# A gated cross-attention layer: both roots of the normalisation from the variance, small loads first at the border, the mask moved from the mapped keys to the values and ones, mapped keys emptied by two engines

## The diff under test

- Normalisation: the mean square of the normalised row is var / (var + eps), so both factors are powers of -1/2 of expressions in the variance, and GpSimd computes them in one instruction of two columns. The normalised row y and its square are no longer made: h comes from x1 minus the mean, the root enters with the row's quantisation scale, and ScalarE writes the base row as scale times x1 plus bias.
- The maximum of the products is taken over 1,024 columns at a time, not 512.
- At the border the biases and the first tiles are loaded ahead of the gate weights and of that batch's stores, and the bias is scaled behind the values of its batch. Six, not four, gate-value pairs use the first two pairs of banks, ahead of the last batch's attention rows.
- Mask: mapped keys are no longer masked; the values, the value bias and the ones are, the latter two by GpSimd for each batch. ScalarE empties the lower half of the mapped keys, VectorE the upper.

The diff, cut to its core:

```diff
 
-                first = (2, 4, 2, 4, 6)[n] if n < 5 else (2, 4, 6)[(n - 2) % 3]
+                first = (2, 4)[n % 2] if n < 6 else (6, 2, 4)[n % 3]
                 return bank[first], bank[first + 1]
...
-                    def load_first_half():
-
-                        load_gate_value(0)
+                    def load_first():
+
                         sp.wait_ge(qmap_mm, NG * NP)
                         for dst, n in ((bo_bc, "L0_xattn_bo"), (wn_bc, "L0_ffn_w_norm")):
                             sp.dma_start(dst, a[n].partition_broadcast(P)).then_inc(bias_ld, 16)
                         for t in range(2):
                             load_tile(t)
+                        load_gate_value(0)
 
...
                                 load_weight("o", wo_ld)
+                            if b == B - 3:
+                                load_first()
...
-                            if b == B - 3:
-                                load_first_half()
...
-                    pool.memset(vones[:, :, HD + NH * HD:VROW], 1.0).then_inc(zeroed, 1)
                     pool.memset(minus_half[:], -0.5).then_inc(zeroed, 1)
                     pool.memset(carried[:], 0.0).then_inc(zeroed, 1)
 
-                    def mask_column(g, r):
-                        b = g * GB + r
-                        if isinstance(g, int) and g == 0 and r == 0:
+                    def mask_of(b, n):
+
+                        return maskT[:, :, b:b + 1].to_broadcast((P, NT, n))
+
+                    def masked_bias_and_ones(b):
+
+                        if b == 0:
                             pool.wait_ge(setup_lo, START_DONE)
-                        if not (isinstance(g, int) and g == 0 and r < 2):
-                            pool.wait_ge(kmap_ok, (b - 1) * 2 * NT)
-                        pool.tensor_copy(mask_cur[:, r % 2, :], maskT[:, :, bass.ds(b, 1)].rearrange("p t o -> p (t o)")
-                                         ).then_inc(mask_ok, 1)
+                            pool.wait_ge(bv_ld, 16 * BV_LOADS)
+                        else:
+                            pool.wait_ge(v_ok, b * NT)
+                        pool.tensor_tensor(bv_masked[:], bv_bc[:].rearrange("p (o h) -> p o h", o=1).to_broadcast((P, NT, H)),
+                                           mask_of(b, H), ALU.mult).then_inc(bv_ok, 1)
+                        if b:
+                            pool.wait_ge(kv_mm, b)
+                        pool.tensor_copy(vones[:, :, 0:HD], mask_of(b, HD)).then_inc(ones_ok, 1)
+                        pool.tensor_copy(vones[:, :, HD + NH * HD:VROW], mask_of(b, HD)).then_inc(ones_ok, 1)
 
                     def rstd(g):
                         pool.wait_ge(ln_step, g * (GB + 2) + GB + 2)
                         pool.tensor_tensor(x_rstd[0:SQ, 1, :], x_rstd[0:SQ, 0, :], minus_half[0:SQ, :], ALU.pow
                                            ).then_inc(rstd_ok, 1)
 
...
 
-                    def power(t, k):
-
-                        pool.wait_ge(ln, t * LN_STEPS + 4 + 2 * k)
-                        pool.tensor_tensor(rs[:, k, 1:2], rs[:, k, 0:1], minus_half[:, 0:1], ALU.pow).then_inc(pow_ok, 1)
+                    def front(t):
+
+                        powers(t)
+                        if t + 1 < NTILE:
+                            lo_part(t + 1)
+                            x_part(t + 1)
+
+                    def powers(t):
+
+                        pool.wait_ge(ln, t * LN_STEPS + 5)
+                        pool.tensor_tensor(rs[:, 1, 0:2], rs[:, 0, 0:2], minus_half[:, 0:2], ALU.pow).then_inc(pow_ok, 1)
+
+                    def group(g, mode):
...
+                    def kmap_lower_out(b, j):
+
+                        act.wait_ge(kmap_mm, 2 * b + 1 + j // 2)
+                        nc.scalar.activation(kmap_half(b, j, 0), kmap_banks(j, 0), ACT.Relu).then_inc(kmap_lower, 1)
...
-                    def square(t):
-
-                        act.wait_ge(ln, t * LN_STEPS + 5)
-                        nc.scalar.activation(hround, y, ACT.Square, accum_out=rs[:, 1, 2:3]).then_inc(sq_ok, 1)
+                    def base_row(t):
+
+                        act.wait_ge(line_ok, t + 1)
+                        nc.scalar.activation(base[:, t % UN, :], x1, ACT.Identity, scale=line[:, 0:1], bias=line[:, 1:2]
+                                             ).then_inc(base_ok, 1)
...
+                            for j in range(NT - 1):
+                                kmap_lower_out(b, j)
                             if opening:
+                                kmap_lower_out(b, NT - 1)
...
-                    def kmap_out(b, r, j, half):
-
-                        n = TT[j][1]
-                        nc.vector.tensor_scalar(
-                            kmap[0:n, kmap_tile(b, j), half * 512:(half + 1) * 512].rearrange("p (k f) -> p k f", k=2),
-                            m_banks[0:n, 2 * half:2 * half + 2, j % 2 * KC * FD:(j % 2 + 1) * KC * FD], 0.0, mask_cur[0:n, r % 2, j:j + 1],
-                            ALU.max, ALU.mult).then_inc(kmap_ok, 1)
+                    def kmap_upper_out(b, j):
+
+                        nc.vector.tensor_scalar(kmap_half(b, j, 1), kmap_banks(j, 1), 0.0, None, ALU.max).then_inc(kmap_upper, 1)
 
                     def ternary(g, mode, r):
...
                         dve.wait_ge(xb_ok, t + 1)
+                        if t:
+                            dve.wait_ge(base_ok, t)
                         link(nc.vector.scalar_tensor_tensor(x1, wo_bank(t)[:], gates[:, 2:3], xb, ALU.mult, ALU.add))
                         link(nc.vector.bn_stats(bn[:], x1))
                         link(nc.vector.bn_aggr(mv[:], bn[:]))
                         link(nc.vector.tensor_scalar(rs[:, 0, 0:1], mv[:, 1:2], EPS, None, ALU.add), False)
-                        dve.wait_ge(pow_ok, 2 * t + 1)
-                        link(nc.vector.tensor_scalar(y, x1, mv[:, 0:1], rs[:, 0, 1:2], ALU.subtract, ALU.mult), False)
-
-                    def mean_square(t):
-
-                        dve.wait_ge(sq_ok, t + 1)
-                        link(nc.vector.tensor_scalar(rs[:, 1, 0:1], rs[:, 1, 2:3], 1.0 / H, EPS, ALU.mult, ALU.add), False)
-                        nc.vector.scalar_tensor_tensor(base[:, t % UN, :], y, gates[:, 3:4], x1, ALU.mult, ALU.add).then_inc(base_ok, 1)
+                        link(nc.vector.tensor_scalar(rs[:, 0, 1:2], mv[:, 1:2], 1.0 + EPS, EPS * EPS, ALU.mult, ALU.add), False)
+
+                    def scales(t):
+
+                        dve.wait_ge(pow_ok, t + 1)
+                        nc.vector.tensor_scalar(line[:, 0:1], rs[:, 1, 0:1], gates[:, 3:4], 1.0, ALU.mult, ALU.add)
+                        nc.vector.tensor_scalar(line[:, 1:2], rs[:, 1, 0:1], mv[:, 0:1], minus_gate[:, 0:1], ALU.mult, ALU.mult
+                                                ).then_inc(line_ok, 1)
 
                     def weighted(t):
 
-                        dve.wait_ge(pow_ok, 2 * t + 2)
-                        link(nc.vector.scalar_tensor_tensor(h, y, rs[:, 1, 1:2], wn_bc, ALU.mult, ALU.mult))
+                        link(nc.vector.scalar_tensor_tensor(h, x1, mv[:, 0:1], wn_bc, ALU.subtract, ALU.mult))
                         link(nc.vector.tensor_reduce(hs[:, 0:1], h, AX_X, ALU.max, apply_absolute_value=True), False)
 
                     def rounded(t):
 
-                        dve.wait_ge(ln, t * LN_STEPS + 8)
-                        link(nc.vector.tensor_scalar(hs[:, 1:2], hs[:, 0:1], EPS, None, ALU.max))
+                        dve.wait_ge(ln, t * LN_STEPS + 7)
+                        link(nc.vector.tensor_scalar(hs[:, 1:2], hs[:, 0:1], rs[:, 1, 1:2], EPS, ALU.mult, ALU.max))
...
+                        dve.wait_ge(hs_ok, t + 1)
                         link(nc.vector.tensor_scalar(hround, h, hs[:, 3:4], ROUND, ALU.mult, ALU.add), False)
...
                                                        ALU.mult, ALU.mult).then_inc(u_ok, 1)
-                        dve.wait_ge(u_ok, n + 1)
-                        nc.vector.tensor_reduce(um[:, j:j + 1], u[:, cols], AX_X, ALU.max, apply_absolute_value=True).then_inc(um_step, 1)
+                        if j % 2:
+                            dve.wait_ge(u_ok, n + 1)
+                            nc.vector.tensor_reduce(um[:, j // 2:j // 2 + 1], u[:, (j - 1) * 512:(j + 1) * 512], AX_X, ALU.max,
+                                                    apply_absolute_value=True).then_inc(um_step, 1)
 
...
                                 lo_ctx(g, mode, r + 1, 0)
-                            dve.wait_ge(mask_ok, b + 1)
                             for j in range(NT):
                                 dve.wait_ge(kmap_mm, 2 * b + 1 + j // 2)
-                                for half in range(2):
-                                    kmap_out(b, r, j, half)
+                                kmap_upper_out(b, j)
...
                             t = b - (B - 2)
-                            if t == -1:
...
```

(124 more changed lines are left out.)

## What the kernel has to compute

```python
q_prime = relu(einsum(heads(layernorm(x), Wq, bq), Wqf))
k_prime = relu(einsum(heads(ctx, Wk, bk), Wkf)) * mask
v = heads(ctx, Wv, bv)
out = q_prime @ (k_prime.T @ v) / (q_prime @ sum(k_prime) + 1e-8)
x = x + tanh(g_xattn) * (out @ Wo.T + bo)
n = (x - mean(x)) / sqrt(var(x) + 1e-5)                # layernorm
h = n * rsqrt(mean(n * n) + 1e-5) * w_norm
value, gate = split(bitlinear(h, w_gv))                # rows scaled by 127 / max(abs(h)), rounded
x = x + tanh(g_ffn) * (n + bitlinear(value * silu(gate), w_out))
```

## The kernel as it stood

| | before |
|---|---|
| median of 3 runs | 1324.89 us (1323.68 to 1326.9) |
| profiled execution | 1322.83 us |
| its span | 1321.1 us |
| TensorE, VectorE, ScalarE, GpSimd busy | 1258.0, 822.5, 487.2, 188.3 us |
| granted TensorE clock, mean | 0.985 |

### Profiler output for the unedited kernel

The page is one execution under the profiler, slowest core; times in us unless marked ns, Lnnn a source line. Parts: engine busy times, 40 slices in busy tenths (PEclk is TensorE's granted clock), DMA queues, the critical chain, the costliest instruction groups (busy, mean ns, idle before and its releaser), DMA issues.

```text
span 1321.1 us, 29143 instructions
## 1 busy us (share of the span) xinstructions
PE 1258.0 (95%) x12579; PEld 980.2 (74%) x12579; DVE 822.5 (62%) x1471; ACT 487.2 (37%) x855; POOL 188.3 (14%) x202
## 2 busy tenths in 40 slices
PE   6999999999999999999999999969979999999996
PEld 5798888989898988888898889858834544445442
DVE  5255536546663763765466367426778989889894
ACT  3344443432333333323323323322335444454442
POOL 0000000000000000000000000002124445445441
PEclk9899999999999999999999999988989999999998
DMA  5143424332232323233222333232434434444342
GB/s 177 42 158 112 136 54 142 90 87 62 70 95 61 106 63 87 63 96 106 61 69 67 82 78 101 67 104 69 137 112 108 108 92 112 108 102 114 93 96 60
DMA packets 182384, 123.85 MB, mean 94 GB/s; under 512 B 123184, under 2 KB 148304, under 8 KB 182128
## 3 DMA queue, kind: packets, MB, share of 16 engines
q1 hardware_dynamic: 182256, 121.98, 33.9%
HBM read 79.87 MB, written 19.40 MB: 75 GB/s over the span
## 4 chain that ended last, share of the span: by engine, by line
PE 68%; DVE 21%; POOL 5%; issue 3%; DMA 2%; ACT 1%; SPq 0%; POOLq 0%; DVEq 0%; ACTq 0%
PE m_banks L1127 16%; PE m_banks L1129 15%; PE m_banks L1128 15%; PE m_banks L1263 7%; PE bank L1220 6%; DVE um L970 5%; DVE u L967 5%; POOL uround L607 4%; PE bank L1198 3%; PE m_banks L1335 2%; PE bank L1236 2%; DVE h L948 2%; DVE o_sb L1104 1%; DVE hs L949 1%; DVE base L943 1%
## 5 line engine op out<-in xcount | busy, mean ns | idle before, releaser
L1127 PE MATMUL m_banks<-ctxT_hi,wkT_hi 128*128 128x362 f32 x512 | 172.9, 338 | 15.4 <-DVE ctxT_lo L845 15.4
L845 DVE TENSOR_TENSOR ctxT_lo<-bank,ctxT_hi 128x512 fp32r<-128x512 f32 (+1 forms) x96 | 62.9, 655 | 175.6 <-ACT ctxT_hi L640 175.6
L899 DVE TENSOR_SCALAR kmap<-m_banks,mask_cur 128x512 f32<-128x512 f32 (+1 forms) x192 | 132.4, 745 | 63.0 <-PE m_banks L1263 63.0
L1128 PE MATMUL m_banks<-ctxT_lo,wkT_hi 128*128 128x362 f32 x512 | 169.0, 330 | 0.0
L1129 PE MATMUL m_banks<-ctxT_hi,wkT_lo 128*128 128x362 f32 x512 | 168.6, 329 | 0.0
L729 ACT ACTIVATE kT<-m_banks,bias_col 128x361 f32<-128x361 f32 x128 | 71.8, 563 | 241.3 <-PE m_banks L1129 241.3
L1127 PE MATMUL m_banks<-wvT_hi,ctxT_hi 128*128 128x512 f32 (+1 forms) x384 | 158.4, 412 | 1.4 <-DVE kmap L899 1.0
L1039 DVE TENSOR_TENSOR vones<-m_banks,bv_bc 128x512 f32<-128x512 f32 (+1 forms) x96 | 66.2, 691 | 146.1 <-PE m_banks L1129 146.1
L1129 PE MATMUL m_banks<-wvT_hi,ctxT_lo 128*128 128x512 f32 (+1 forms) x384 | 151.9, 395 | 0.0
L1128 PE MATMUL m_banks<-wvT_lo,ctxT_hi 128*128 128x512 f32 (+1 forms) x384 | 151.9, 395 | 0.0
L1362 PE MATMUL m_banks<-wgvT,hT 128*128 128x512 bf16 x544 | 125.9, 382 | 7.5 <-DMA hT<-hq 7.5
(11 more groups left out here) (139 smaller groups left out, 2041.3 us busy)
## 6 DMA issues: line engine op xcount, KB each, us to landing
ctx_nat<-in_ctx SPq DMA_DIRECT2D x32, 512.0 KB, 5.0
w_stage<-in_L_ffn_w_gv SPq DMA_DIRECT2D x32, 512.0 KB, 4.0
w_stage<-in_L_ffn_w_out SPq DMA_DIRECT2D x16, 512.0 KB, 4.6
ctx_nat<-in_ctx SPq DMA_DIRECT2D x32, 210.0 KB, 5.3
x_nat<-in_x SPq DMA_DIRECT2D x8, 800.0 KB
attn_scratch<-attn_sb SPq DMA_DIRECT2D x32, 200.0 KB, 3.4
attn_in<-attn_scratch SPq DMA_DIRECT2D x25, 256.0 KB, 3.0
x_in<-in_x SPq DMA_DIRECT2D x25, 256.0 KB, 3.2
```

Source lines behind the costliest of these rows:

```text
L899: nc.vector.tensor_scalar(kmap[0:n, kmap_tile(b, j), half * 512:(half + 1) * 512].rearrange("p (k f) -> p k f", k=2), m_banks[0:n, 2 * hal ...
L1127: nc.tensor.matmul(out_, lh, rh, start=(k == 0), stop=False)
L1128: nc.tensor.matmul(out_, lh, rl, start=False, stop=False)
```

## A guess before measuring

TensorE was taken to bound the kernel almost everywhere, so VectorE savings count only where TensorE waits. The terms 13 + 4 + 9 + 1 + 2 = 29 us took 1324.9 to 1296 us, range 1284 to 1307.

## On the chip

The edit hardly moved the run time (+0.37%).

| | before | after |
|---|---|---|
| median | 1325.55 us (15 runs) | 1329.66 us (15 runs, 1326.92 to 1334.98) |
| ratio after to before | | 1.0037, 95% interval 1.0025 to 1.0049 |
| profiled execution, its span | 1322.83, 1321.1 us | 1329.26, 1327.5 us |

What follows compares the result with a forecast made beforehand.

Steps and rivals of the forecast that it cites:

- The step that failed: Second part: VectorE loses over 2 us of a tile's 13.8 us, TensorE becomes the bound, about 9 us comes back.
- The border, 13 us: Between 860 and 900 us, TensorE idle 14.3 us: earlier small loads and later bias scaling take off 13 us.
- The attention, 2 us: Attention: half of the emptying goes to ScalarE; TensorE idles only 1.5 us in 220, so 2 us of 800.
- The second border stretch, 4 us: Between 940 and 980 us, TensorE idle 6.4 us: root step, square and y row leave the normalisation chain, 4 us.
- The last drain, 1 us: End of the second part: one or two us more come back in the last drain, 1 in the sum.
- The strongest way to the other side: GpSimd's 1,536-element multiplication per batch slows VectorE or delays values, 2 us or more each, ending near 1332 us; slower: 0.04.

## Looking back

### Why the prediction was wrong

**Main cause.** In the second part a tile's gate rows are made by ScalarE, its product rows (value times gate) by VectorE, and GpSimd's rounding of the products marks each tile. The change moved a tile's base row from VectorE to ScalarE and put it between the first and the second gate row of the tile before. It needs two scales that VectorE writes only behind the first product row, so ScalarE stood idle for 1.12 us, wrote the base row for 0.81 us, and the gate row that VectorE needs next came late: VectorE idle for 1.98 us there. From one rounding to the next a tile took 15.06 us, not 13.81; 0.92 us of these 1.25 lie between the first and the second product row, the rest behind them. With nothing else changed, the base row issued behind the gate rows brought a tile to 13.13 us and the kernel from 1329.7 to 1287.0 us, ratio to the kernel before 0.9713 (0.9681 to 0.9745). So the outcome of the change is a gain of 26.0 us up to the first tile's rounding and a loss of 32.2 us from there to the last one's.

**The step that failed** is "TensorE becomes the bound, so only its idle 2.9% of 320 us, about 9 us, comes back". It took over 2 us less on VectorE in each tile as enough to free TensorE, and did not follow the moved work to where it went. VectorE was busy 88% before (123.31 of 140 us), but the tile is a loop through engines: rounding on GpSimd, its conversion and the gate rows on ScalarE, product rows on VectorE, rounding again. The base row was off that loop's ScalarE part before, and inside it after. VectorE's savings came much as forecast: 1.1 us less work in each tile (over ten tiles 111.71 us, not 122.77) and 0.95 us less waiting for the root. They bought only other idle time: for ten tiles TensorE was busy 135.80 of 150.56 us, before 135.18 of 138.15. With the base row behind the gate rows the step does hold: TensorE was busy for 140.00 of 140 us, and from the first rounding to the last it took 318.2 us, 11.5 less than before.

The Trainium skill's page "Perfetto Trace Analysis", section "Optimizing Scalar/DVE Operations", says that offloading work to ScalarE may make sense where VectorE is saturated. The runs here add the condition: the same base row on ScalarE gave 1329.7 us in one place of its queue and 1287.0 us in another, and on VectorE 1303.0 us. The same section says that breaking up instructions may let work be completed sooner where VectorE or ScalarE is not saturated but causes idle time on other engines; here four maxima of 512 columns in place of two of 1,024 took the changed kernel from 1329.7 to 1344.4 us, because the first of them delayed the scales.

**The parts ahead of the first rounding.** Three stretches add up to nearly all of the 26.0 us: from the third batch's key products to the 30th's, from there to the last batch's, and from there to the first rounding. Before, and then after (start:end, length, busy us of TensorE, its weight loads, VectorE, ScalarE and GpSimd, clock, DMA share, GB/s):

```profile
86.69:855.51 768.82, 762.68 (x9331) 677.33 (x9330) 434.66 (x646) 267.30 (x496) 18.80 (x35) 1.00 0.30 85
855.51:924.86 69.35, 54.89 (x655) 48.95 (x654) 28.48 (x42) 17.35 (x32) 7.68 (x7) 0.88 0.29 83
924.86:975.06 50.20, 42.50 (x499) 32.46 (x498) 38.70 (x67) 16.14 (x28) 5.05 (x6) 0.97 0.47 140
```

```profile
85.96:846.02 760.06, 759.44 (x9331) 677.01 (x9329) 401.05 (x565) 313.21 (x577) 98.40 (x89) 1.00 0.30 86
846.02:897.77 51.75, 51.75 (x655) 46.47 (x653) 24.90 (x42) 20.84 (x37) 9.47 (x10) 1.00 0.40 116
897.77:949.08 51.31, 44.65 (x511) 33.49 (x510) 34.40 (x55) 16.81 (x27) 6.53 (x8) 0.99 0.44 132
```

**The border, 13 us:** right. The new load order and the later scaling of the bias alone took 13.4 us off the kernel before (ratio 0.9904, 0.9882 to 0.9926), and a wait of TensorE for VectorE of 14.1 us was gone. In the whole change the border's stretch became 17.6 us shorter, with these two alone 11.4 us (one execution each); which other part of the change gave the rest was not tested.

**The attention, 2 us:** right in kind, too small. The first stretch is 8.8 us shorter, for the same 9331 matmuls. The kernels with the base row in another place and the one with four maxima, which share this part with the changed one, took 758.9 to 759.6 us for it; the kernel with the new load order alone, which has the old attention, took 768.8 us again. TensorE's idle time in it fell by only 5.5 us (6.14 to 0.62), so the idle time that the profile shows understated what there was to gain. Whether the mask's new place or ScalarE's share of the emptying gave it was not tested.

**The second border stretch, 4 us:** wrong. The shorter normalisation did not bring the first rounding nearer: the stretch took 51.3 us, not 50.2, and TensorE idled in it for 6.7 us, not 7.7. The cause stays open; the trace shows 12 more matmuls in it than before.

**The last drain, 1 us:** not seen. From the last rounding to the end it took about 16.5 us before and after.

**The strongest way to the other side** was GpSimd's new multiplication holding up VectorE or the values, at 2 us or more for each of 32 batches. Its price did not add up: 32 times 2 us on 1296 is 1360 us, not 1332. The outcome near 1330 us is close to its figure by luck alone, since the stretch in which that multiplication runs became faster.

### What to carry to other kernels

Work that is moved off a busy engine takes a place in another engine's queue: before pricing the move, write down what the moved instruction waits for, and which instruction behind it in that queue the busy engine needs next. In a pipeline whose tiles run in a loop through several engines, the distance from one tile's mark to the next is the number to forecast, by adding the loop's steps, not the busy share of its fullest engine. A row that is needed only later belongs behind everything that is needed first.

### What the runs showed of the hardware

VectorE and GpSimd held each other up where both worked on SBUF. In the changed kernel four normalising rows take 4.35 us when GpSimd's masked bias starts just behind their start, against 1.92 us for the four at the kernel's opening; from the timelines of VectorE (19.50 and 111.36) and of GpSimd:

```profile
19.50 1.92 DVE L901 TENSOR_SCALAR x_nat<-x_nat,x_mv,x_rstd 100x512 f32<-100x512 f32 x4 [1.22 <-POOL x_rstd L579]
...
111.36 4.35 DVE L901 TENSOR_SCALAR x_nat<-x_nat,x_mv,x_rstd 100x512 f32<-100x512 f32 x4
111.52 2.99 POOL L570 TENSOR_TENSOR bv_masked<-bv_bc,maskT 128x1536 f32<-128x1536 f32 x1 [10.06 <-DVE vones L1068]
```

GpSimd's multiplication took 2.99 us there, against a median of 2.76. This came back in each later group and cost nothing, since TensorE was busy without a gap there. In the second part the same may explain the base row on VectorE, 1.02 us where 0.55 was reckoned: it started while a GpSimd instruction of 1.26 us was at work and ended 0.29 us behind it. The Trainium skill's page "SBUF — State Buffer", section "SBUF: two separate sides", says that VectorE, in some of its operations, and GpSimd share a pair of ports as an exclusive lock for a whole instruction. The longest single normalising row, 2.98 us against a median of 0.54, agrees with one row waiting out one multiplication of 2.99 us.

With the base row behind the gate rows and TensorE busy without a gap in the second part, a tile takes 13.13 us at a granted clock of 1.00; that only less work on TensorE would shorten it further is an inference that no run tested.
